# Narrower sum windows, a second TensorE pick in every third chunk, and source distances taken on ScalarE, in a graph layer on one core

## The edit

1. The window of a chunk has 72 columns instead of 128 (`WIN`), in the one-hot, in the window's product and in the sum; the test for the other path becomes 72. (The largest span of a chunk in the inputs given is 65.)
2. In chunks from 5 on whose number divides by 3, the last two tiles are picked, and POOL gathers six. There are 63 such chunks (6, 9, ..., 192).
3. `spread_src` spreads the sources of all picked tiles of a chunk in one product. ACT subtracts the partition numbers (an Identity with the bias `minus_node`) ahead of its relu of the chunk before; DVE keeps the copy into PSUM, once for the chunk.
4. `compare_src` is one instruction of 49 blocks for each pick instead of three, and a pick waits once.
5. `dst_rows`, used only at the start, lies in `XZ` instead of `onehot`; the starts of the blocks of 128 come from an iota of their own on POOL.

```diff
+    WIN = 72
+    NWIN = -(-N // WIN)
...
     def picked_tiles(c):
-        return [TILES - 1] if X <= c < NC else []
+        if not X <= c < NC:
+            return []
+        return [TILES - 2, TILES - 1] if c % 3 == 0 else [TILES - 1]
...
-        onehot = [sb(f"onehot{u}", [P, TILES, W]) for u in range(SLOTS)]
+        onehot = [sb(f"onehot{u}", [P, TILES, WIN]) for u in range(SLOTS)]
...
-        match = [sb(f"match{u}", [P, P], i16) for u in range(2)]
+        match = [sb(f"match{u}", [P, 2 * P], i16) for u in range(2)]
...
-        dst_rows = [onehot[1 + h][:, :, :].rearrange("p t w -> p (t w)").bitcast(i32) for h in range(2)]
+        dst_rows = [XZ[:, h * CHUNK:(h + 1) * CHUNK].bitcast(i32) for h in range(2)]
...
-        p_windows = [p_messages[u][D:P, 0:W] for u in range(SLOTS)]
+        p_windows = [p_messages[u][D:P, 0:WIN] for u in range(SLOTS)]
...
+            nc.gpsimd.iota(block_start_i[:, :], pattern=[[W, NW]], base=0, channel_multiplier=0)
...
+            def match_src(c):
+
+                q, n = c - X, len(picks_of[c]) * P
+                act.wait_ge(s_src_spread, q + 1)
+                if q >= 2:
+
+                    act.wait_ge(s_match_copied, q - 1)
+                nc.scalar.activation(match[q % 2][:, 0:n], p_bc[:, 0:n], ACT.Identity,
+                                     bias=minus_node[:, 0:1]).then_inc(s_match, 1)
...
                     copy_x_rows_T(c + 1)
+                if picks_of[c + 2]:
+                    match_src(c + 2)
                 rectify(c)
...
-                for b0, b1 in PICK_PARTS:
-                    nc.vector.tensor_tensor(onehot_src[k % SLOTS][:, b0:b1, :],
-                                            p_match[k % 2].bitcast(i16).unsqueeze(1).to_broadcast([P, b1 - b0, P]),
-                                            block_start[:, b0:b1, :], ALU.is_equal).then_inc(s_onehot_src, 1)
+                sources = p_match[q % 2][:, t * D:(t + 1) * D].bitcast(i16)
+                nc.vector.tensor_tensor(onehot_src[k % SLOTS][:, :, :],
+                                        sources.unsqueeze(1).to_broadcast([P, NW, P]),
+                                        block_start[:, :, :], ALU.is_equal).then_inc(s_onehot_src, 1)
...
-                columns = XZ[D:P, bass.ds(start, W)]
+                columns = XZ[D:P, bass.ds(start, WIN)]
...
+                    if picks_of[c + 2]:
+                        copy_match(c + 2)
                     for k in picks_of[c + 2]:
-                        match_src(k)
-                        compare_src(k)
+                        compare_src(c + 2, k)
...
-                nc.tensor.matmul(p_bc[:, 0:P],
+                nc.tensor.matmul(p_bc[:, 0:(TILES - j) * P],
                                  ident[0:n, c - h0 * P:c - h0 * P + 1].to_broadcast([n, P]),
-                                 src_ones[h0][0:n, j * P - RUN:(j + 1) * P - RUN],
+                                 src_ones[h0][0:n, j * P - RUN:CHUNK - RUN],
```

More of the change, by code:

```diff
@@ L138, in gnn_residual_layernorm_kernel @@
         node_i = sb("node_i", [P, 1], i32)
-        node = sb("node", [P, 1])
+        minus_node = sb("minus_node", [P, 1])
         ident = sb("ident", [P, P])
-        count = sb("count", [P, W], i32)
-        window_start = sb("window_start", [P, NW])
-        window_start_i = sb("window_start_i", [P, NW], i32)
+        count = sb("count", [P, WIN], i32)
+        window_start = sb("window_start", [P, NWIN])
+        window_start_i = sb("window_start_i", [P, NWIN], i32)
+        block_start_i = sb("block_start_i", [P, NW], i32)
         ones = sb("ones", [1, P])
@@ L173, in gnn_residual_layernorm_kernel @@
         spread = sb("spread", [1, 1], i32)
-        update_T = [onehot[k][0:D, 0:XB, :].rearrange("p t w -> p (t w)") for k in range(SLOTS)]
+        update_T = [onehot[k][0:D, :, :].rearrange("p t w -> p (t w)")[:, 0:XB * W] for k in range(SLOTS)]
         total = sb("total", [P, NW])
@@ L194, in gnn_residual_layernorm_kernel @@
         p_update = p_Y
-        p_count = p_dve[:, 0:W]
-        p_match = [p_dve[:, W + u * D:W + (u + 1) * D].bitcast(i32) for u in range(2)]
-        p_windows = [p_messages[u][D:P, 0:W] for u in range(SLOTS)]
+        p_count = p_dve[:, 0:WIN]
+        p_match = [p_dve[:, P + u * P:P + (u + 1) * P].bitcast(i32) for u in range(2)]
+        p_windows = [p_messages[u][D:P, 0:WIN] for u in range(SLOTS)]
         s_ident = sem("s_ident")
@@ L348, in _ @@
                                     base=0, pattern=[[-1, P]], channel_multiplier=1).then_inc(s_ident, 1)
-            nc.gpsimd.iota(count[:, :], pattern=[[1, W]], base=0, channel_multiplier=0)
-            nc.gpsimd.iota(window_start_i[:, :], pattern=[[W, NW]], base=0,
-                           channel_multiplier=0)
+            nc.gpsimd.iota(count[:, :], pattern=[[1, WIN]], base=0, channel_multiplier=0)
+            nc.gpsimd.iota(window_start_i[:, :], pattern=[[WIN, NWIN]], base=0, channel_multiplier=0)
+            nc.gpsimd.iota(block_start_i[:, :], pattern=[[W, NW]], base=0, channel_multiplier=0)
             nc.gpsimd.iota(node_i[:, :], pattern=[[1, 1]], base=0, channel_multiplier=1).then_inc(s_iota, 1)
@@ L437, in copy_block_start @@
             def copy_block_start(b0, b1):
-                nc.scalar.copy(block_start[:, b0:b1, :], window_start_i[:, b0:b1].unsqueeze(2)
+                nc.scalar.copy(block_start[:, b0:b1, :], block_start_i[:, b0:b1].unsqueeze(2)
                                .to_broadcast([P, b1 - b0, P])).then_inc(s_block_start, 1)
@@ L587, in _ @@
             link(nc.vector.tensor_tensor(widest[:, :], widest[:, :], span[0:1, 2:3], ALU.max))
-            nc.vector.tensor_scalar(spread[:, :], widest[:, :], float(W), None, ALU.is_ge).then_inc(s_base, 1)
+            nc.vector.tensor_scalar(spread[:, :], widest[:, :], float(WIN), None, ALU.is_ge).then_inc(s_base, 1)
             dve.wait_ge(s_base_spread, 1)
@@ L632, in compare @@
                     out=onehot[c % SLOTS][:, 0:tiles, :], in0=count_b[:, 0:tiles, :], scalar=start,
-                    in1=nodes.unsqueeze(2).to_broadcast([P, tiles, W]),
+                    in1=nodes.unsqueeze(2).to_broadcast([P, tiles, WIN]),
                     op0=ALU.add, op1=ALU.is_equal).then_inc(s_onehot, 1)
@@ L878, in pick @@
                     pe.wait_ge(s_pick_summed, k - 1)
-                for part, (b0, b1) in enumerate(PICK_PARTS):
-                    pe.wait_ge(s_onehot_src, k * len(PICK_PARTS) + part + 1)
-                    for b in range(b0, b1):
-                        last = nc.tensor.matmul(p_pick[k % 2][:, 0:3 * D], onehot_src[k % SLOTS][:, b, :],
-                                                Y_parts[:, b, :], start=(b == 0), stop=(b == NW - 1))
+                pe.wait_ge(s_onehot_src, k + 1)
+                for b in range(NW):
+                    last = nc.tensor.matmul(p_pick[k % 2][:, 0:3 * D], onehot_src[k % SLOTS][:, b, :],
+                                            Y_parts[:, b, :], start=(b == 0), stop=(b == NW - 1))
                 last.then_inc(s_picked, 1)
@@ L899, in all_windows @@
                 pe.wait_ge(s_messages, c + 1)
-                with pe.Fori(0, NW) as w:
-                    pe.wait_ge(s_onehot, c * NW + w + 1)
+                with pe.Fori(0, NWIN) as w:
+                    pe.wait_ge(s_onehot, c * NWIN + w + 1)
                     sum_window(c)
@@ L914, in chunks @@
                         transpose_x_rows(c + 1)
-                    for k in picks_of[c + 2]:
-                        spread_src(k)
+                    if picks_of[c + 2]:
+                        spread_src(c + 2)
                     for k in picks_of[c + 1]:
```

41 lines of the change are left out of this document (20 added, 21 removed).

## The computation

```python
features = H[src]                                   # a row of 64 for each edge
Y = relu(concat([features, Xe], 1) @ M_W.T + M_b)   # a message for each edge
Z = segment_sum(Y, dst, 6250)                       # summed by destination
H_next = relu(concat([H, Z], 1) @ U_W.T + U_b)
out = layernorm(H + H_next)
```

## The kernel as it stood

| | us |
|---|---|
| median of 3 runs (lowest to highest) | 1763.48 (1763.09 to 1763.78) |
| the profiled execution | 1761.72 |
| its span, first to last instruction | 1759.9 |
| busy in it: PE, DVE, POOL, ACT | 1545.4, 1306.5, 1311.7, 277.6 |

### One profiled run, no edit

One profiled execution on the slowest core, in us unless ns is written; L12 is line 12 of the kernel. 1 busy time (PEld: TensorE's weight loads), 2 busy tenths in 40 slices (PEclk: granted clock), 3 DMA queues, 4 the chain that ended last, 5 costly groups with the idle time before them and its releaser, 6 DMA issues.

```text
span 1759.9 us, 36738 instructions
## 1 busy us (share of the span) xinstructions
PE 1545.4 (88%) x15413; PEld 1456.6 (83%) x15413; DVE 1306.5 (74%) x1816; ACT 277.6 (16%) x457; POOL 1311.7 (75%) x1396
## 2 busy tenths in 40 slices
PE   6999889888888888998888888989898888888885
PEld 5898888888888888888888888888888888888882
DVE  6877777777777777777777777777777777777773
ACT  4421111111111111111111111111111111111113
POOL 6777777777777777777777777777777777777773
PEclk9999999999999999999999999999999999999997
DMA  7222222222222222222222222222222222222212
GB/s 165 63 64 57 58 57 57 57 58 57 58 58 61 58 58 57 58 58 58 57 58 57 57 57 58 57 57 57 58 58 57 58 57 58 57 57 58 58 41 42
DMA packets 145883, 105.27 MB, mean 60 GB/s; under 512 B 98203, under 2 KB 122732, under 8 KB 145714
## 3 DMA queue, kind: packets, MB, share of 16 engines
q1 hardware_dynamic: 100660, 56.18, 12.4%
q0 software_dynamic: 43936, 45.06, 11.8%
q10 hardware_dynamic: 1118, 1.62, 0.4%
HBM read 99.55 MB, written 3.20 MB: 58 GB/s over the span
## 4 chain that ended last, share of the span: by engine, by line
POOL 74%; issue 24%; PE 1%; DMA 0%; DVE 0%; ACT 0%; POOLq 0%; DVEq 0%; ACTq 0%
POOL gathered L355 74%; PE p_messages L935 1%; PE p_messages L889 0%; DMA src_first<-in_src_dram 0%; POOL Y L382 0%; PE p_edges_T L946 0%; DMA gathered<-Y_rows,src_all 0%; PE p_bc L946 0%; POOLq L102 0%; ACT messages L474 0%; DVE p_messages L658 0%; DVE Y L728 0%; DVE total L731 0%; ACT onehot L505 0%; DVE XZ L682 0%
## 5 line engine op out<-in xcount | busy, mean ns | idle before, releaser
L355 POOL DMA_INDIRECT gathered<-Y_rows,src_all x1330 | 1255.0, 944 | 405.4 <-issue 405.4
L882 PE MATMUL p_pick<-Y_parts,onehot_src 128*128 128x192 bf16 x9310 | 800.3, 247 | 0.0
L882 PEld LDWEIGHTS p_pick<-Y_parts,onehot_src 128*128 128x128 bf16 x9310 | 775.3, 98 | 2.4
L674 DVE TENSOR_TENSOR onehot_src<-p_dve,block_start 128x2176 bf16<-128x2176 int16 x570 | 675.1, 1239 | 6.7 <-DVE p_dve L665 0.2
L889 PE MATMUL p_messages<-onehot,messages 128*64 128x128 f32 x3126 | 390.8, 279 | 181.0 <-ACT messages L474 180.9
L889 PEld LDWEIGHTS p_messages<-onehot,messages 128*64 128x64 f32 x3126 | 342.6, 139 | 217.0 <-ACT messages L474 214.5
L658 DVE TENSOR_TENSOR p_messages<-p_messages,gathered 128x512 f32<-128x512 f32 x191 | 133.3, 698 | 375.4 <-issue 343.0
L474 ACT ACTIVATE messages<-p_messages 128x512 f32<-128x512 f32 x196 | 116.8, 596 | 894.6 <-DVE p_messages L658 889.9
L631 DVE SCALAR_TENSOR_TENSOR onehot<-p_dve,base,dst_all 128x1024 f32<-128x1024 f32 x195 | 248.3, 1273 | 0.0
L850 PE MATMUL p_messages<-w_edges,edges_T 128*128 128x128 f32 x1564 | 213.3, 280 | 3.7 <-ACT edges_T L464 2.3
L464 ACT COPY edges_T<-p_edges_T 128x512 f32<-128x512 f32 x196 | 114.5, 584 | 548.9 <-PE p_edges_T L832 547.0
(11 more groups left out here) (99 smaller groups left out, 195.9 us busy)
## 6 DMA issues: line engine op xcount, KB each, us to landing
edges<-in_edge_attr_dram SPq DMA_DIRECT2D x190, 192.0 KB
gathered<-Y_rows,src_all POOLq DMA_INDIRECT x1330
edges<-in_edge_attr_dram SPq DMA_DIRECT2D x191, 64.0 KB
Y_rows<-Y SPq DMA_DIRECT2D x6, 256.0 KB
out_dram<-Y SPq DMA_DIRECT2D x6, 256.0 KB
edges<-in_edge_attr_dram SPq DMA_DIRECT2D x5, 256.0 KB
xb<-in_x_dram SPq DMA_DIRECT2D x1, 768.0 KB
gathered<-in_x_dram,src_first POOLq DMA_INDIRECT x40
```

The costliest lines, as they stand in the source:

```text
L355: nc.gpsimd.indirect_dma_start(out=gathered[c % G][0:parts, j * D:(j + 1) * D], out_offset=None, in_=table, in_offset=bass.IndirectOffsetO ...
L674: nc.vector.tensor_tensor(onehot_src[k % SLOTS][:, b0:b1, :], p_match[k % 2].bitcast(i16).unsqueeze(1).to_broadcast([P, b1 - b0, P]), bloc ...
L882: last = nc.tensor.matmul(p_pick[k % 2][:, 0:3 * D], onehot_src[k % SLOTS][:, b, :], Y_parts[:, b, :], start=(b == 0), stop=(b == NW - 1))
```

## Timing with the edit

The kernel now needs 3.9% less time.

The changed kernel takes 1693.17 us (median of 4 runs, 1692.73 to 1694.36) where the kernel before takes 1763.40 beside it: a ratio of 0.9605, interval 0.9593 to 0.9617. The direction and nearly the whole size came as forecast: 70 us gained of the 75 that were expected. The 5 us between 1688 and 1693 have a cause of their own, at the very end of the kernel.

What follows compares the result with a forecast made beforehand. POOL's gathers bound the kernel, with PE about 1 us a chunk behind; afterwards PE leads by a hair. 1761.72 - 72.1 (along PE) - 3.2 (tail) = 1686.4, plus 1.8 for the median: 1688, range 1679 to 1712.

Steps and rivals of the forecast that it cites:

- POOL's floor: POOL's gathers: 63 fewer at 1.248 us save 78.6 us, giving 1683.1 if nothing else became late.
- PE's three chunks: PE's steady loop: window 1.16, spacing 0.064, second pick 4.26; three chunks cost 25.02 us against POOL's 24.97.
- The first rival: PE's window: load and matmul cannot go below 0.0825 us, so the window is 1.46 and the time 1745; 7%.
- The sum along PE: PE from add_edges(7) at 87.0 to add_edges(194) at 1645.2; window of 194 at 1649.0, 72.1 us earlier.
- The tail windows: PE's window of 194 and the tail's, now 3.67 and 1.54 us, would take about 1.4 and 0.6 without the pause.
- the gain of 3.2: End of PE's work: the two last windows get shorter, taking 3.2 us more off the total.
- The clock: PE's granted clock in the long stretch: no falls to half counted; five would be 8.5 us, held by the range.
- DVE: DVE's work: 21.1 us busy in three chunks, up to 0.8 a chunk of waiting for ACT, still under 25.0.
- ACT: ACT's added subtraction ahead of the relu, priced near 0.38 us, done before the window is due: 0 on the time.
- a window that doesn't shrink: Second rival, PE's window: spacing stays 0.11, 141 us above the forecast, 1829; 4% together with DVE as bound.
- the bound on DVE: Third rival: DVE decides from some 4.5 us a comparison; at twice 3.55, some 2300; 4% together with the second.
- POOL as the bound: Fourth rival: at a window spacing of 0.062 POOL stays the bound, 1682 to 1685, the forecast's lower edge.

Runs made afterwards that it cites:

- the short picks: The changed kernel with each pick over 33 of the 49 blocks of nodes, timed beside the kernel before: 1687.38 us, ratio 0.9573.

## Looking back

### Why the prediction was right, step by step

**POOL's floor** of 1683.1 without an end that grows: the runs in which POOL is the bound give 1687.4 and 1687.9, of which POOL's drain makes some 5 (in the one with the short picks it ends at 1684.8, SP's at 1679.6). The 63 gathers were worth what was said; the rest is the drain.

**PE's three chunks**: 25.02 forecast, 25.00 measured. The spacing came out at 0.0625 (taken: 0.064), the window at 1.15 (1.16), the second pick with its spread at 4.26 as summed. This was the term on which the sum hung, and it was sized from four turns in a row at the end of the kernel, whose loads have twice the columns of the window's. The first rival, a floor of 0.0825, had the right idea and the wrong height: the floor is 0.058. The Trainium skill ("TensorE: Matmul & The Clock Gate", section "Back-to-back issue gap") gives about 81 ns for sustained pairs at 128 columns. As a floor for this loop, which would give that rival's time, the trace does not bear it out: 16 pairs in a row, in each of 190 chunks, stand 62.5 ns apart at 72 columns, and at 128 they stood 0.11 apart. The same page's "LDWEIGHTS (loading the stationary operand)" gives columns / 1.2 in ns, an estimate of 53 ns for 64 columns; the 58 ns at which the spacing stops shrinking agree with that within a tenth. But by the same formula a load of 128 columns takes 107 ns, an estimate too, and the turns with such loads stand 0.06 apart. So the agreement at 64 columns does not show that the load is the floor.

**The sum along PE.** `add_edges(7)` was put at 87.0 and came at 86.89; `add_edges(194)` at 1645.2 and came at 1643.86, the 0.02 by which three chunks were oversized, 62 times; the window of 194 at 1649.0 and came at 1648.24, since from `add_edges(194)` to it 4.4 pass where 3.8 were counted. Up to there the forecast is right within 0.8 us of 1649, with two small errors that partly cancel. The timeline of the changed kernel's end, PE:

```profile
1643.86 1.08 PE L870 MATMUL p_messages<-w_edges,edges_T 128*128 128x128 f32 x8
...
1647.01 0.68 PE L870 MATMUL p_messages<-w_edges,edges_T 128*128 128x128 f32 x4 [0.55 <-ACT edges_T L471]
1648.24 1.21 PE L908 MATMUL p_messages<-onehot,messages 128*64 128x72 f32 x16 [0.55 <-ACT messages L491]
1650.71 0.59 PE L908 MATMUL p_messages<-onehot,messages 128*64 128x72 f32 x6 [1.25 <-ACT messages L491]
1654.40 3.65 PE L954 MATMUL p_messages<-XZ,w_update 128*64 128x512 f32 x4 [3.10 <-issue]
```

**The tail windows** last 1.21 and 0.59, forecast as 1.4 and 0.6; the waits of 3.67 and 5.18 are gone as said. But the gain of 3.2 is not all kept: PE then stands 3.10 before the first update, where the kernel before stood 2.03 (its row, from its own timeline of PE):

```profile
1729.65 2.79 PE L935 MATMUL p_messages<-XZ,w_update 128*64 128x512 f32 x3 [2.03 <-issue]
```

So the first update starts 6.16 after the window of 194 instead of 8.55, a gain of 2.4. What keeps the rest back can be seen in a branch of PE's sequencer (PEldq), the `pe.If` around the path over all windows. It is run twice, and the second time, behind the last chunk, it takes 3.51 us now and took 3.39 before (duration ns min/median/max, first and last start us):

```profile
L942 PEldq COMPARE_BRANCH  x2: 88/1798/3509, 36.3 to 1650.7; - x2
```

```profile
L923 PEldq COMPARE_BRANCH  x2: 88/1738/3389, 35.9 to 1726.1; - x2
```

In both kernels it starts with the tail window and ends 0.2 ahead of the first update, which so comes 3.6 to 3.7 behind the start of the tail window, however short that window is. The 0.94 that the prediction counted for a shorter tail window lay off the path. Why the branch takes so long is not shown.

**The step that failed** is what lies behind that. The sum held everything after the tail windows to be as before. It is not. Two stretches of the change, then one of before, clock share third last:

```profile
1652.50:1660.00 7.50, 5.60 (x10) 1.53 (x10) 0.00 (x0) 1.36 (x2) 0.00 (x0) 0.54 0.02 4
1660.00:1676.00 16.00, 14.22 (x66) 5.61 (x65) 11.47 (x24) 10.42 (x19) 7.32 (x8) 1.00 0.09 18
```

```profile
1720.00:1733.00 13.00, 8.57 (x26) 5.16 (x26) 1.98 (x5) 1.66 (x3) 1.65 (x2) 0.50 0.05 10
```

Over the 7.50 us from 1652.50 the granted clock is 0.54 in the mean, near its lower level of half. The kernel before had a low stretch there too, but it began earlier, ahead of the window of 194. So in both kernels the first four updates run slowly (3.65 and 3.61), while the first turns and the two updates behind them do so only after the change; here those of the change, then of before:

```profile
1657.97 0.69 PE L965 MATMUL p_edges_T<-ident,onehot 64*128 64x64 f32 x4
1658.59 1.65 PE L954 MATMUL p_messages<-XZ,w_update 128*64 128x512 f32 x2
```

```profile
1733.18 0.46 PE L946 MATMUL p_edges_T<-ident,onehot 64*128 64x64 f32 x4
1733.57 1.07 PE L935 MATMUL p_messages<-XZ,w_update 128*64 128x512 f32 x2
```

From the first update to SP's drain pass 1685.3 - 1654.40 = 30.9; before it was 1759.7 - 1729.65 = 30.05. And from SP's drain to the end of the profiled execution pass 1692.73 - 1685.3 = 7.4 instead of 1761.72 - 1759.7 = 2.0, for POOL's drain. The miss of the profiled execution, 1692.73 against 1686.4, is then: -0.8 at the window of 194, +0.8 of gain not kept, +0.85 of slower updates, +5.4 at the drain: 6.3. The median then lies 0.4 above the profiled execution where 1.8 was taken, which leaves 5.2.

**The clock** of the long stretch: no fall was counted, and there is none between 160 and 1640 us, where PE never pauses. The fall at 255.2 is gone, and so are the waits that stood ahead of it.

**DVE**: 21.1 forecast in three chunks, 20.4 measured; one piece of 49 blocks takes 3.42 where three pieces took 3.55. The wait for ACT's distances was bounded by 0.8 a chunk and is 0.3 (52.6 us over 178 chunks), and it is slack. **ACT**'s new step takes 0.41 and its place is free, as the run with the distances on DVE shows.

**The rivals**: the wide window gives 1837 (1829 forecast for a window that doesn't shrink), the bound on DVE is real at 5.18 us a comparison and, by the working above, from 4.6, POOL as the bound gives 1687 to 1688, above the 1682 to 1685 that it was priced at by the same drain.

### What to carry to other kernels

When one engine paces a loop and another has only a little slack, price the two edits as a pair: here the shorter window without the second pick was worth 3 us, the second pick without the shorter window would have cost 74, and both together gained 70. Look for the share at which the two engines are level, and then for what is cheap on the one that became the bound (six columns less gave the last 5 us). And follow the sum to the last instruction of every engine: a closing step that was hidden behind another can come out, as POOL's drain did, a gain can lie behind a step that does not shrink, as PE's branch, and no steady-state sum holds either.

### What the runs showed of the hardware

- POOL's closing drain lasted 4.76 to 11.46 us, the same within 5 ns for the same gathers in eight kernels, whether the last gather was 30 or 71 us past; where it is the longer one, it ends the kernel.
- The window's float32 matmuls, with a weight load of 64 columns ahead of each, stood 0.109 us apart at 128 columns, 0.0625 at 72, and 0.058 at 56 and at 36, so 0.058 is a floor here. Turns with loads of 128 columns stood 0.06 apart, so that the load is the floor is not shown.
- PE's granted clock was 0.54 in the mean of the 7.5 us from 1652.5, in and behind the pause of 3.10 us that followed pauses of 0.55, 0.55 and 1.25; the update took 0.85 us longer than in the kernel before, whose low stretch came earlier. From 160 to 1640 us, in which PE never paused, the share was 1.00.
- A branch of PE's sequencer past a path not taken lasted 3.39 us in the kernel before and 3.51 in the change, and it set when the update began.
